# A graph layer's scatter stage: a longer ring for the indices, table fills in small pieces at the start, and a head without degree counts

## The diff under test

The index ring holds six quads, and the wait before an index write is for the scatter of six quads ago. The three fills are issued one after the other as soon as the zeros are there, in pieces of 4 KB from 104 partitions (before: 13 KB pieces from 128, issued after xk blocks 1, 3 and 12). Only two blocks of degree counts stay in the head, behind all xk groups; the others go between the quads. Two of the first quad's four windows are loaded over ScalarE's queue.

```diff
-    ZF = 5
+    ZF = 2
-    FILL = 2
+    FILL = 8
...
-        FW = TR // P // FILL * D
-        fill_after = {1: 0, 3: 1, 12: 2}
+        IQ = 6
+        FP = 104
+        FW = TR // FP // FILL * D
...
-        HEAD_DB = 7
-        deg_at = {2 + (b - HEAD_DB) * 3 // 2: b for b in range(HEAD_DB, NDB)}
+        HEAD_DB = 2
+        deg_at = {2 + (b - HEAD_DB) * 6 // 5: b for b in range(HEAD_DB, NDB)}
...
-                idx = sb(st, "idx_q", [P, 12], I32)
+                idx = sb(st, "idx_q", [P, 4 * IQ], I32)
...
                             for j in range(4):
+                                if k == 0 and j >= 2:
+                                    continue
                                 g = sum_tiles[sum_of[t + j]][0]
...
-                            r, s, t = k % 2, 4 * (k % 3), ND + 4 * k
+                            r, s, t = k % 2, 4 * (k % IQ), ND + 4 * k
...
-                            if k >= 3:
+                            if k >= IQ:
                                 for j in range(4):
-                                    dve.wait_ge(q_add[s + j], 16 * (k // 3))
+                                    dve.wait_ge(q_add[4 * (k % 3) + j], 16 * ((k - IQ) // 3 + 1))
...
-                            act.dma_start(table[r].rearrange("(p a n) c -> p a (n c)", p=P, a=FILL),
-                                          zeros[:, None, :].broadcast_to([P, FILL, FW])).then_inc(s_tables[r], 16)
+                            act.dma_start(table[r].rearrange("(p a n) c -> p a (n c)", p=FP, a=FILL),
+                                          zeros[0:FP, None, :].broadcast_to([FP, FILL, FW])).then_inc(s_tables[r], 16)
...
+                        for r in range(TABLES):
+                            fill(r)
                         for j in (9, 10, 11):
                             cleared(j)
...
-                            if b in fill_after:
-                                fill(fill_after[b])
...
+                        act.wait_ge(m_tab0, 3)
+                        for g in range(NI):
+                            act.wait_ge(s_xst[g], 16)
+                        for j in (2, 3):
+                            g = sum_tiles[sum_of[ND + j]][0]
+                            at = act.snap(act.value_load(mbase_i[0:1, g:g + 1], min_val=0, max_val=NP - W) * D)
+                            act.dma_start(win[j * SW:(j + 1) * SW, 0, :],
+                                          xk_f[bass.ds(at, SW * D)].rearrange("(n c) -> n c", c=D)).then_inc(q_win[0], 16)
                         act.wait_ge(s_const, CONST_STEPS)
...
                             xk_group(i)
-                            for b in range(*((0, 0), (0, 1), (1, 3), (3, 5), (5, HEAD_DB))[i]):
-                                degree(b)
+
+                        for b in range(HEAD_DB):
+                            degree(b)
...
-                            pool.indirect_dma_start(table[table_of[i]][:, :], bass.IndirectOffsetOnAxis(ap=idx[:, s:s + 1], axis=0),
+                            pool.indirect_dma_start(table[table_of[i]][:, :], bass.IndirectOffsetOnAxis(ap=idx[:, i % (4 * IQ):i % (4 * IQ) + 1], axis=0),
```

## What the kernel has to compute

```python
gathered = edge_val[:, None] * x[edge_col]
agg = jax.ops.segment_sum(gathered, edge_row, num_segments=N_NODES)
out = jnp.matmul(agg, kernel) + bias          # L0: relu, x + out, layer norm
...
m = _mlp(concat([h[src], h[dst], edge_attr]), eW1, eb1, eW2, eb2)   # L1, after it
agg = jax.ops.segment_sum(m, dst, num_segments=h.shape[0])
h_upd = _mlp(concat([h, agg]), nW1, nb1, nW2, nb2)
return _layer_norm(h + h_upd, ln_gamma, ln_beta)
```

## The kernel as it stood

| what | before |
| --- | --- |
| measured time, median of 3 | 1370.94 us |
| profiled execution, its own time | 1373.59 us |
| profiled execution, span | 1371.8 us |
| first indirect add starts / last one starts | 61.9 us / 476.5 us |
| busy, share of the span: TensorE, VectorE, ScalarE, GpSimd | 83%, 58%, 48%, 58% |
| moved by DMA in the first and second slice of 34.3 us | 339 and 247 GB/s |

### Its profile

The page is one execution under the profiler, slowest core; times in us unless marked ns, Lnnn a source line. Parts: engine busy times, 40 slices in busy tenths (PEclk is TensorE's granted clock), DMA queues, the critical chain, the costliest instruction groups (busy, mean ns, idle before and its releaser), DMA issues. The chain is left out here.

```text
span 1371.8 us, 21858 instructions
## 1 busy us (share of the span) xinstructions
PE 1143.7 (83%) x4757; PEld 519.1 (38%) x4757; DVE 789.1 (58%) x2211; ACT 662.5 (48%) x1643; POOL 799.2 (58%) x673
## 2 busy tenths in 40 slices
PE   5476677786788829967999999999999899699996
PEld 4343333332566614432222222222233333255654
DVE  8388788989533244616555555555566566233454
ACT  2345455445232203325777776777788688111011
POOL 0178888877777704347777776777766563123222
PEclk9778899879899959998999999999999999899998
DMA  8777788778777757959888888888999885212110
GB/s 339 247 116 117 118 134 122 121 108 115 115 117 113 87 170 272 347 196 308 271 262 255 251 256 268 268 260 254 270 287 267 241 265 174 80 53 78 54 41 33
DMA packets 149673, 255.50 MB, mean 186 GB/s; under 512 B 24396, under 2 KB 85965, under 8 KB 148764
## 3 DMA queue, kind: packets, MB, share of 16 engines
q0 software_dynamic: 62512, 136.01, 43.3%
q1 hardware_dynamic: 86060, 107.63, 26.1%
q10 hardware_dynamic: 960, 10.35, 1.9%
HBM read 190.79 MB, written 63.11 MB: 185 GB/s over the span
## 5 line engine op out<-in xcount | busy, mean ns | idle before, releaser
L1307 POOL DMA_INDIRECT gat_ma<-A_scratch,sci x392 | 375.7, 958 | 162.6 <-issue 97.4
L1425 PE MATMUL ps_p_ma<-rhs_ma,lhs_ma 96*128 96x512 f32 x784 | 404.2, 625 | 42.3 <-DVE gat_ma L1329 22.1
L829 POOL DMA_INDIRECT table_scratch<-msg_q,idx_q x204 | 330.0, 1617 | 100.7 <-issue 55.6
L1390 ACT ACTIVATE gat_ma<-gat_ma 128x512 f32<-128x512 f32 x392 | 242.4, 618 | 141.4 <-DVE gat_ma L1329 141.3
L1329 DVE TENSOR_TENSOR gat_ma<-ps_p_ma,gat_ma 128x512 f32<-128x512 f32 x392 | 258.8, 680 | 3.7 <-PE ps_p_ma L1425 3.4
L1425 PEld LDWEIGHTS ps_p_ma<-rhs_ma,lhs_ma 96*128 96x128 f32 x784 | 121.9, 190 | 279.3 <-issue 187.1
L749 PE MATMUL ps_k_d<-kr_d,lw_d 128*128 128x250 f32 (+3 forms) x376 | 153.4, 525 | 74.8 <-DVE M L607 48.9
L1347 DVE TENSOR_TENSOR sumT<-ps_t_ma,sumT 128x128 f32 x264 | 75.0, 284 | 128.6 <-PE ps_t_ma L1444 121.6
L1376 ACT ACTIVATE sq_ma<-drow_ma,nwin 32x128 f32<-32x128 int32 (+1 forms) x264 | 116.0, 440 | 19.5 <-DMA drow_ma<-in_dst_row 19.5
L749 PEld LDWEIGHTS ps_k_d<-kr_d,lw_d 128*128 128x128 f32 x376 | 72.4, 223 | 130.2 <-issue 72.5
L1436 PE MATMUL ps_a_ma<-gat_ma,hot_ma 128*32 128x512 f32 x784 | 104.8, 607 | 3.2 <-ACT gat_ma L1390 3.2
(11 more groups left out here) (152 smaller groups left out, 1367.2 us busy)
## 6 DMA issues: line engine op xcount, KB each, us to landing
rhs_ma<-B_scratch SPq DMA_DIRECT2D x264, 64.0 KB
srow_q<-in_src_row SPq DMA_DIRECT2D x51, 256.0 KB, 4.1
lhs_ma<-in_eaT SPq DMA_DIRECT2D x98, 128.0 KB
table_scratch<-M ACTq DMA_DIRECT2D x3, 3328.0 KB, 17.2
part<-table_scratch SPq DMA_DIRECT2D x15, 640.0 KB, 6.2
win_q<-xk_scratch SPq DMA_DIRECT2D x204, 32.0 KB
A_scratch<-ao SPq DMA_DIRECT2D x25, 256.0 KB, 3.4
B_scratch<-bo SPq DMA_DIRECT2D x25, 256.0 KB, 2.3
```

What stands on the lines that cost most here:

```text
L829: pool.indirect_dma_start(table[table_of[i]][:, :], bass.IndirectOffsetOnAxis(ap=idx[:, s:s + 1], axis=0), msg[:, s, :], None, compute_op= ...
L1307: pool.indirect_dma_start(gat[:, t % NGAT, :], None, A_d[:, :], bass.IndirectOffsetOnAxis(ap=sci[:, t:t + 1], axis=0)).then_inc(m_gat[t % ...
L1390: act.activation(gat[:, t % NGAT, :], gat[:, t % NGAT, :], ACT.Relu).then_inc(m_relu, 1)
L1425: pe.matmul(ps_p[:, t % 4, :], lhs[0:SW + EA, t % (4 * NQ), :], rhs[0:SW + EA, b % 8, :], start=True, stop=True).then_inc(m_prod, 1)
```

## Expected

Up to the second layer one chain was taken to set the time: x, xk, its store, window loads, then GpSimd's 204 indirect adds. 1370.9 - 9 (head) - 5 (stream) = 1357 us, range 1345 to 1368.

## Timing with the edit

New time over old: 1.0054, so slower.

The changed kernel takes 1379.66 us, the median of 6 runs (1376.27 to 1381.92), the kernel before, measured beside it, 1371.33 us (6 runs). The ratio is 1.0054, with a 95% interval of 1.0031 to 1.0078: slower by about 8 us, where 14 us less was forecast. The profiled execution has a span of 1375.7 us, against 1371.8 us before.

What follows compares the result with a forecast made beforehand.

Steps and rivals of the forecast that it cites:

- The head's gain of 9 us: Before the first indirect add: it should start at about 53 us, not 61.95 us, 9 us gained.
- the stretch of the adds: GpSimd's 204 indirect adds, first to last, 414.6 us before: 5 us gained by less waiting.
- the last store about 7 us earlier: In the head: with xk groups back to back, the last xk store issues about 7 us earlier than at 46.45 us.
- 2 us more by two queues: First window loads: the first four take some 4 us to issue; two queues save 2 us.
- the old landing time of 17.2 us: Fills in the head: each 3.3 MB fill took 17.2 us to land; now they run beside the x loads.
- The strongest way to slower: Fills crowd out x and index columns; last store some 6 us later, stream returns nothing: 1377 us; chance of slower 0.10.
- The ring: Index ring in the add stretch: longer, it removes most of VectorE's 27.6 us wait for old scatters; stream gain 5 us.
- a bound of 16 us: In the add stretch: GpSimd waited 30.6 us for messages, 14.6 us before the first add; at most 16 us returns.
- The five degree blocks: VectorE takes five more degree blocks into the add stretch, about 10 us, held against the stream's gain.

## Looking back

### Why the prediction was wrong

**The main cause.** The change makes the kernel slower because its fills, in 4 KB pieces from 104 partitions, are moved more slowly, and the last xk store, which the window loads wait for, lands among them. Up to the first window load the kernel moves some 18.5 MB: at 341 GB/s in 54.3 us before, at 267 GB/s in 69.0 us after. With the same change, the same early issue, and only the pieces as they had been (13 KB from 128 partitions) the first add started at 59.7 us instead of 76.0 us, and the kernel took 0.9913 of the time before (0.9883 to 0.9943) instead of 1.0054. That is 1.4%, or some 19 us by the ratios (15.8 us by the two medians, 12.0 us by the start of the last add). When the 13 KB fills are issued doesn't matter: issued between the xk blocks, as before, the ratio was 0.9900, within the interval. With 4 KB pieces from 104 partitions it does: issued between the xk blocks they made the kernel slower still, 1.0114 (1.0086 to 1.0143).

**What in the fills' form costs.** The 104 partitions do. With them the 16 DMA engines were 0.78 to 0.95 busy in the stretches of 5 us from 20 to 50 us although fills waited, whether the pieces had 4 KB or 16 KB; with early fills from 128 or 64 partitions they were 1.00 to 1.04 busy from 20 to 40 us. The traces also record every piece that was moved: of the early fills from 104 partitions at most 13 pieces were being moved at one time (14 for 0.03 us), of those from 64 and 128 partitions up to 16. The Trainium skill says (DMA: Bandwidth & Descriptors, Why a DMA increments its semaphore by 16 and not by 1) that a DMA uses the largest number of engines up to 16 that divides the slowest dimension of both its sides, which makes 13 for 104 and 16 for 128 and 64; the traces agree with 13 and 16, though no row names the single engines. Going from 104 to 64 partitions at 4 KB brought the first add 6.7 us forward (76.0 to 69.3). Going from 104 partitions with 16 KB pieces to 128 with 13 KB, all issued early, brought it 28.7 us forward (88.4 to 59.7).

That small pieces cost as such is not shown. 4 KB pieces from 64 partitions filled all engines and still moved only 299 to 322 GB/s from 15 to 45 us, where 13 KB pieces from 128 moved 419 to 436 GB/s from 10 to 40 us, and the first add came 9.6 us later (69.3 against 59.7). But the size and the partitions differ there together, and at 104 partitions larger pieces were no cheaper: the queue of the fills took 2.5% of the 16 engines' span with 16 KB pieces and 2.3% with 4 KB, and the first add came at 88.4 us with 16 KB.

Idle engines alone do not explain the price either. With 104 partitions the summed time of the fills' queue rose too, from 1.8% with 13 KB pieces of 128 partitions to 2.5% with 16 KB pieces of 104; why is not shown. The addresses change with the partitions (32 KB of the table to each of 104, 26 KB to each of 128, 52 KB to each of 64), and no run varied them by themselves.

**The head's gain of 9 us did not exist.** The forecast of 1357 us took 9 us off for the head and 5 us for the stretch of the adds. For the head it followed the work: xk groups back to back, the last store about 7 us earlier and into less fill traffic, so the first add about 7 us earlier and 2 us more by two queues. With the old fills and the rest of the change the last store did go out 9.1 us earlier (37.38 against 46.45 us). The windows came at 54.24 against 54.32 us all the same: from the store's issue to their first load it was 16.9 us instead of 7.9 us. In the changed kernel the store went out at 49.49 us and the windows came at 69.01 us, so the first add started 14.1 us later and not 9 us earlier. The step that failed is to read the head as a chain of computing: from 35 to 50 us the DMA engines were 0.98 to 1.01 busy at 378 to 385 GB/s in the kernel before, and this store, issued earlier into full engines, didn't land earlier. The 2 us of the two queues were right there: 5.7 instead of 7.6 us from the window loads to the first add. In the changed kernel this part took 7.0 us.

**The fills were priced as unchanged.** The prediction took the old landing time of 17.2 us and the old 339 GB/s as if a fill had one price, and asked only whether x would get its share. x was in time: when ScalarE came free, TensorE ran the remaining xk groups through without a wait for x. What had changed was the rate at which the head's bytes moved, 267 GB/s instead of 341, and the form of the fills, which changed it, stood in the diff. The strongest way to slower that was named, x landing behind the fills, came out near the measured time (1377 us) by another mechanism, so that nearness is luck.

**ScalarE's issue, a tempting story, is not the main cause.** Issuing three fills held ScalarE for 21.86 us and TensorE waited 11.4 us for it; the last store went out 3.0 us later than before. But with 13 KB pieces issued early the last store was just as late (49.15 us) and the windows followed 4.9 us later, not 19.5 us. And with 16 KB pieces from 104 partitions the issue took 3.43 us, and the first add still came 12.4 us later than in the changed kernel.

**The ring was undersized in the sum.** It was given 5 us, with a bound of 16 us. Alone in the old kernel it brought 9.9 us (the stretch of the adds 404.7 instead of 414.6 us, ratio 0.9926). GpSimd's waiting for messages inside the stretch went from 16.0 us to 0.3 us, while its waits for earlier adds to land grew from 14.6 to 17.8 us and those for indices from nothing to 1.8 us. The five degree blocks that the change adds to the stretch, which the prediction held against the gain, showed no cost that can be seen: the stretch was 405.3 and 405.6 us with them and 13 KB pieces. The changed kernel's own 401.0 us is some 4 us shorter still, and why is not shown: two kernels with a later head, their first add at 88.4 us, had 405.8 and 407.4 us. So of a head 14.1 us longer the last add kept 0.5 us.

**What stays open.** The medians differ by 8.3 us, the two profiled spans by 3.9 us. The remaining 4.4 us lie in which execution was profiled: that of the kernel before took 1373.59 us, 2.3 us above its median, that of the changed kernel 1377.54 us, 2.1 us below. Of the 3.9 us the last add explains 0.5 us. Behind it the profiles show 895.3 us before and 898.7 us after (span less start of the last add), though nothing there was changed. Over the kernel before, the changed one and the six variants this part lay between 894.1 and 899.7 us, with no order in it that the change would explain: 895.3 us with the old fills, 899.7 us with the early 13 KB ones. This part of the difference has no cause shown.

### What to carry to other kernels

Look at the DMA share and GB/s of a stage before you shorten its computing: where all engines are busy, as here up to 50 us, a store that is issued earlier may land no earlier. Price a DMA by its form too: the same three fills of 3.3 MB cost this kernel some 16 us more of head in 4 KB pieces from 104 partitions than in 13 KB pieces from 128, and a partition count that keeps the DMA share below 1 with a backlog waiting is a warning. A ring that makes an engine wait for slots can be worth lengthening even if that engine is not the bottleneck, when its program order makes others wait: here it was worth 9.9 us.

### What the runs showed of the hardware that was not expected

- Issuing can hold an engine. Three fills took ScalarE 21.86 us in 832 pieces each from 104 partitions (19.4 us of it the third) and 14.18 us from 64, 3.43 us in 208 pieces of 16 KB, and 2.06 us in 256 pieces of 13 KB. The Trainium skill says of issuing from several engines (DMA: Bandwidth & Descriptors, Issuing engines are not separate DMA queues) that the time to initiate a DMA is usually small beside the DMA itself; here it was 21.86 us, against the 65 us from 7 to 72 us in which the pieces moved, and the measurement decides.
- Beside early fills an x load landed later the larger their pieces were: after 16.6 and 17.3 us in the median with 4 KB pieces (104 and 64 partitions), 21.2 us with 13 KB (128) and 24.8 us with 16 KB (104), against 8.5 us in the kernel before, where the fills came later. From 104 partitions it mattered: with 16 KB pieces TensorE waited 10.37 us for the last group of x, and the first add came 12.4 us later than with 4 KB.
- A load behind fills on the same queue can come late. With 4 KB pieces from 104 partitions issued between the xk blocks, two window loads that ScalarE had issued by 70.1 us ended at 85.0 us, right after the last fill piece of that queue (84.8 us), while the DMA share fell to 0.20 and no engine computed.
